# Attention over 4096 pixels: maxima redistributed over the passes of chunk 0, statistics turned one tile earlier, low halves shared with POOL

**Profile.** The page is one execution under the profiler, slowest core; times in us unless marked ns, Lnnn a source line. Parts: engine busy times, 40 slices in busy tenths (PEclk is TensorE's granted clock), DMA queues, the critical chain, the costliest instruction groups (busy, mean ns, idle before and its releaser), DMA issues.

```text
span 427.3 us, 10639 instructions; the slowest of 8 cores (425.8 to 427.3 us)
## 1 busy us (share of the span) xinstructions
PE 413.1 (97%) x3368; PEld 272.6 (64%) x3368; DVE 365.8 (86%) x625; ACT 318.9 (75%) x619; POOL 64.4 (15%) x69
## 2 busy tenths in 40 slices
PE   8989898999999999999999999999999999999995
PEld 7654555556666666666666666666666666766664
DVE  5959779999878999899989998899889999966655
ACT  3867797769877777777777677768777777788893
POOL 6523664332311010000000010001000100000000
PEclk9999999999999999999999999999999999999998
DMA  7801000000000010002000110001000200020201
GB/s 187 250 5 30 28 2 3 0 2 3 2 2 0 22 57 2 2 2 75 2 2 3 37 38 2 3 21 55 2 2 2 75 2 1 2 50 27 76 0 38
DMA packets 9732, 11.87 MB, mean 28 GB/s; under 512 B 3646, under 2 KB 4752, under 8 KB 9680
## 3 DMA queue, kind: packets, MB, share of 16 engines
q1 hardware_dynamic: 9492, 11.01, 9.1%
q10 hardware_dynamic: 188, 0.19, 0.2%
HBM read 7.81 MB, written 3.15 MB: 26 GB/s over the span
## 4 chain that ended last, share of the span: by engine, by line
PE 85%; DVE 5%; issue 3%; SPq 2%; DMA 2%; ACT 1%; POOL 0%; DVEq 0%; ACTq 0%; POOLq 0%
PE acc_bank L674 29%; PE s_bank L649 12%; PE s_bank L636 12%; PE m_bank L546 12%; PE s_bank L637 12%; DVE part_max L991 3%; DMA x_stage<-x_parts 2%; SPq L365 2%; PE y_bank L724 1%; PE y_bank L722 1%; PE y_bank L723 1%; PE y_bank L710 1%; DVE p_lo L1105 1%; ACT p_hi L890 0%; PE acc_bank L567 0%
## 5 line engine op out<-in xcount | busy, mean ns | idle before, releaser
L890 ACT ACTIVATE p_hi<-s_bank 128x512 f16<-128x512 f32 x255 | 151.5, 594 | 84.6 <-PE s_bank L649 84.6
L1105 DVE TENSOR_TENSOR p_lo<-s_bank,p_hi 128x512 f16<-128x512 f32 x247 | 169.3, 685 | 38.0 <-ACT s_bank L898 36.1
L991 DVE TENSOR_REDUCE part_max<-m_bank 128x1 f32<-128x512 f32 x256 | 172.4, 681 | 7.5 <-PE m_bank L546 7.1
L898 ACT ACTIVATE s_bank<-s_bank 128x512 f32<-128x512 f32 x247 | 147.5, 597 | 0.0
L674 PE MATMUL acc_bank<-v_ops,p_hi 128*128 128x193 f16 x1024 | 146.9, 246 | 0.2
L674 PE MATMUL acc_bank<-v_ops,p_lo 128*128 128x97 f16 x1024 | 140.8, 207 | 1.4 <-POOL p_lo L456 1.3
L674 PEld LDWEIGHTS acc_bank<-v_ops,p_lo 128*128 128x128 f16 x1024 | 98.7, 97 | 17.9 <-issue 6.5
L674 PEld LDWEIGHTS acc_bank<-v_ops,p_hi 128*128 128x128 f16 x1024 | 100.0, 98 | 14.3 <-issue 1.2
L546 PE MATMUL m_bank<-q_hi,k_hi 96*128 96x512 f16 x256 | 97.2, 380 | 4.9 <-DVE part_max L991 4.1
L649 PE MATMUL s_bank<-k_hi,q_hi 98*128 98x512 f16 x255 | 97.0, 380 | 0.0
L636 PE MATMUL s_bank<-k_lo,q_hi 96*128 96x512 f16 x255 | 96.7, 379 | 0.0
(11 more groups left out here) (167 smaller groups left out, 269.5 us busy)
## 6 DMA issues: line engine op xcount, KB each, us to landing
x_stage<-x_parts SPq DMA_DIRECT2D x16, 256.0 KB, 7.9
y_sb<-x SPq DMA_DIRECT2D x8, 384.0 KB, 3.5
y<-y_sb SPq DMA_DIRECT2D x14, 192.0 KB, 2.2
y<-y_sb SPq DMA_DIRECT2D x4, 96.0 KB, 1.9
k_hi<-max_rows SPq DMA_DIRECT2D x20, 1.0 KB, 2.0
k_hi<-k_hi SPq DMA_DIRECT2D x2, 96.0 KB, 2.2
w_in<-w_parts ACTq DMA_DIRECT2D x1, 144.0 KB, 3.2
w_in<-w_parts SPq DMA_DIRECT2D x1, 144.0 KB, 3.4
```

Of the source, the lines that this page charges most:

```text
L890: nc.scalar.activation(p_hi[:, g % P_RING, :], s, ACT.Exp, bias=P_SHIFT, scale=exp_scale)
L898: nc.scalar.activation(full, s, ACT.Exp, bias=P_SHIFT, scale=exp_scale).then_inc(p_done, 1)
L991: nc.vector.tensor_reduce(part_max[:, kt, qb:qb + 1], m_bank[number % M_RING][:, :], axis=AX.X, op=ALU.max).then_inc(max_taken, 1)
L1105: nc.vector.tensor_tensor(p_lo[:, g % P_RING, :], s_bank[g % S_RING][:, :], p_hi[:, g % P_RING, :], ALU.subtract).then_inc(p_lo_done, 1)
```

**Starting point.**

| what | value |
|---|---|
| time, median of 3 runs | 429.64 us (429.37 to 429.78) |
| span of the profiled execution, slowest core | 427.3 us |
| spans of the eight cores | 425.8 to 427.3 us |
| PE busy | 413.1 us (97%) |
| DVE busy | 365.8 us (86%) |
| ACT busy | 318.9 us (75%) |
| POOL busy | 64.4 us (15%) |
| low half on DVE (line 1105) | x247, mean 685 ns |
| low half on POOL (line 456) | x8, mean 1153 ns |
| maximum on DVE (line 991) | x256, mean 681 ns |

**Computes.**

```python
# x: (8, 192, 64, 64); LATENT = 96, N = 4096
t = einsum('bchw,oc->bohw', x, Wt) + bt
Q, V, K = t[:, :96], t[:, 96:192], t[:, 192:]          # each (b, 96, 4096)
score = einsum('bcq,bck->bqk', Q, K) / sqrt(96)
index = softmax(score, axis=1)                         # over the queries, for each key
out = einsum('bcq,bqk->bck', V, index)
out = einsum('bchw,oc->bohw', out, Wd) + bd
return out + x
```

**Patch.** Three things are changed. The maxima of later passes are no longer spread evenly over the pairs of tiles of chunk 0: the four pairs of pass 0 get 3, 5, 6 and 6 of them (14 in all before), and the ten following pairs get the other 32 (38 before); within a pair they are spread over both tiles. The transpose of the statistics stands ahead of the projection of k1, and the spreading of them ahead of that of k2. POOL makes the low half of tiles 9, 13, 17, 21, 25 and 29 besides 0 to 7; its program is reordered for that, and its wait for the maxima of pass 1 ahead of tile 1 is gone.

```diff
--- before.py
+++ after.py
@@ -108,12 +108,17 @@
 
 
 
+    FIRST_RATES = (3, 5, 6, 6)
     EARLY_MAXES = 4
     AHEAD = 2
     MAX_AT = [{} for _ in PASSES]
     early = [(p, n) for p in range(1, FIRST) for n in range(BASE[p + 1] - BASE[p])] + [(FIRST, n) for n in range(MAXES)]
     early = early[EARLY_MAXES:]
     early_pairs = [(p, r) for p in range(FIRST) for r in range(0, BASE[p + 1] - BASE[p], 2)][:-AHEAD]
+    for pair, rate in enumerate(FIRST_RATES):
+        MAX_AT[0][2 * pair] = early[:rate]
+        early = early[rate:]
+    early_pairs = early_pairs[BASE[1] // 2:]
     for i, (p, r) in enumerate(early_pairs):
         MAX_AT[p][r] = early[i * len(early) // len(early_pairs):(i + 1) * len(early) // len(early_pairs)]
     for p in range(FIRST - 1, LAST_PASS - 1):
@@ -127,10 +132,11 @@
     def maxima_at(p, r):
 
         due = MAX_AT[p].get(r - r % 2, ())
-        return due[r % 2:r % 2 + 1], due[2 + r % 2:3] if r % 2 == 0 else due[3:]
-
-
-    POOL_LO = list(range(BASE[1]))
+        half = (len(due) + 3) // 2
+        return due[r % 2:r % 2 + 1], due[2:half] if r % 2 == 0 else due[max(half, 2):]
+
+
+    POOL_LO = [*range(BASE[1]), *range(BASE[1] + 1, BASE[FIRST], 4)]
 
     TURN_AT = [QT - 8] * LAST_PASS + [6]
     PROJECT_AT = [[QT - 5, QT - 1]] * LAST_PASS + [[10, 13]]
@@ -469,8 +475,6 @@
             copy_lo("q", 3)
             copied_v_lo(1)
             pool_lo(0)
-
-            pool.wait_ge(max_rows_done, 4)
             pool_lo(1)
             pool_lo(2)
             copied_v_lo(2)
@@ -480,20 +484,24 @@
             copied_v_lo(3)
             pool_lo(6)
             pool_lo(7)
+            copy_lo("q", 4)
+            pool_lo(9)
+            copied_v_lo(4)
             first_parts(0)
-            copy_lo("q", 4)
-            copied_v_lo(4)
             copy_lo("q", 5)
             copy_lo("q", 6)
+            pool_lo(13)
             copied_v_lo(5)
             copy_lo("q", 7)
             pool.wait_ge(wd_landed, 16)
             pool.wait_ge(scale_step, V_POWER_KNOWN)
             nc.gpsimd.tensor_tensor(wd_in[0:L, :], wd_in[0:L, :], v_power[0:L, :].broadcast_to([L, C]), ALU.mult)\
                 .then_inc(wd_scaled, 1)
+            pool_lo(17)
             first_parts(1)
             copied_v_lo(6)
             copy_lo("k", 1)
+            pool_lo(21)
             copied_v_lo(7)
             pool.wait_ge(first_joined, FIRST - 1)
             pool.wait_ge(factor_done, 1)
@@ -501,10 +509,12 @@
                                     acc_first[:, :, :, 0:L + 1].rearrange("p f s v -> p (f s) v"),
                                     first_factor[:, :].unsqueeze(2).broadcast_to([P, (FIRST - 1) * KT, L + 1]),
                                     ALU.mult).then_inc(first_joined, 1)
+            pool_lo(25)
             pool.wait_ge(wd_scaled, 1)
             pool.wait_ge(wd_hi_done, 1)
             nc.gpsimd.tensor_tensor(wd_lo[:, :], wd_in[:, :], wd_hi[:, :], ALU.subtract).then_inc(wd_done, 1)
             copy_lo("k", 2)
+            pool_lo(29)
             copy_lo("k", 3)
 
             for c in range(CHUNKS - 1):
@@ -726,11 +736,12 @@
             pe.wait_ge(columns_set, 1)
             multiply_ones(WARM)
             for kind, i in (("k", 0), ("q", 0), ("v", 0), ("q", 1), ("v", 1), ("q", 2), ("v", 2), ("q", 3), ("v", 3),
-                            ("q", 4), ("v", 4), ("q", 5), ("v", 5), ("k", 1)):
+                            ("q", 4), ("v", 4), ("q", 5), ("v", 5)):
                 make_tile(kind, i)
             turn_stats()
+            make_tile("k", 1)
+            spread_stats()
             make_tile("k", 2)
-            spread_stats()
             make_tile("q", 6)
             make_tile("v", 6)
             turn_v(0)
```

**Outcome.** Change in run time: -0.33%.

The changed kernel takes 428.11 us (median of 7 runs, 427.6 to 428.43) against 429.57 us for the kernel before (428.82 to 429.78): the ratio is 0.9967, 95% interval 0.9956 to 0.9979. It is 1.5 us faster, where 4.6 us had been forecast; 428.11 us lies above the range.

The account below looks back on a forecast made before the run. DVE was taken to bound passes 1 and 2 of chunk 0, with PE the bound after the change. 4.8 - 1.3 + 1.3 + 0.6 = 5.4 us, discounted to 4.6 us, gave 425.0 us, range 422.9 to 427.3 us.

Parts of the forecast that it names:

- That about 4.8 us can be had in passes 1 and 2, as DVE sets the pace there: Chunk 0, tiles 8 to 31: DVE's 3.62 us per tile pair gives way to PE's 3.05 us, saving 4.8 us net.
- twelve pairs: Tiles 8 to 31: each of twelve pairs falls from 3.62 to 3.05 us, 6.8 us before about 2 us taken back.
- That both reliefs count in that stretch: Passes 1 and 2: six maxima moved and six low halves given to POOL cut DVE's pair to about 2.8 us.
- pass 0 as + 1.3 - 1.3 us: Pass 0: six more maxima add 1.3 us on PE, and losing PE's wait for POOL takes off 1.27 us.
- the 1.27 us in which PE waited for POOL: Pass 0: PE's wait for POOL's second low half, held back by the wait for the second maxima, goes.
- That statistics turned earlier save 0.6 us: Ahead of the first maximum: turning the statistics one tile earlier removes a 0.62 us wait.
- That chunks 1 to 7 neither add nor take back: Chunks 1 to 7: bound by PE throughout, so the change neither adds nor takes back time there.

**Why the prediction was wrong: pass 0 had no room for six more maxima.**

**Main cause.** The change moves six maxima from the 24 tiles of passes 1 and 2 into the 8 tiles of pass 0. There each costs as much as it saves later. With only the count of pass 0 put back to 14, tiles 0 to 8 took 13.38 us instead of 16.92 us and tiles 8 to 32 took 44.07 us instead of 40.28 us: 3.54 us paid, 3.79 us won, 0.25 us net. The measured gain of 1.5 us (ratio 0.9967, 0.9956 to 0.9979), where 4.6 us had been forecast, is the difference of large terms, and not the 4.8 us that passes 1 and 2 were to save.

**That about 4.8 us can be had in passes 1 and 2, as DVE sets the pace there: near in size, and partly by luck.** The 24 tiles take 40.28 us instead of 44.69 us, 4.4 us less. But DVE did not set the pace alone: with POOL's six tiles and the maxima in place, DVE was busy for 3.1 us less, the stretch was only 1.04 us shorter, and PE's share of the chain of waits rose from about 64% to 84%. The rates of the prediction, 0.6 us on DVE for each low half and each maximum and 0.22 us on PE for each maximum above two in a pair of tiles, put that relief at about 3 us. And it counted twelve pairs, where the last two hold two maxima each and took 2.80 and 2.78 us both before and after (within 0.01 us), so all of the 4.4 us comes from ten pairs.

**That both reliefs count in that stretch: wrong for the low halves.** With the maxima alone (POOL's six tiles back on DVE) the stretch was 4.09 us shorter than before, with both 4.41 us, so POOL's share is 0.32 us beside the moved maxima. A pair of tiles took 2.8 us with two maxima, 2.97 us at best with three, as PE's own rate has it, and 3.81 us at best with four, whether POOL made one of its low halves or not. So what matters is whether a pair holds a fourth maximum. A low half that leaves DVE frees DVE only; a maximum that leaves takes 0.22 us of PE with it and one more exchange through the two banks, which is the likely reason; no run here changes the number of banks. In the text written ahead of the experiments I had expected 41 us for the kernel with POOL's tiles and the old maxima; it took 43.65 us, so I had made a mistake of the same kind a second time.

**The step that failed: pass 0 as + 1.3 - 1.3 us.** The prediction charged six maxima at PE's 0.22 us each, counted on DVE's idle time, and took off the 1.27 us in which PE waited for POOL. Tiles 0 to 8 grew by 3.12 us instead of nothing. Two terms were mis-sized: the six maxima cost 3.54 us instead of 1.3 us, and all else in the change took 0.42 us off that stretch (13.80 to 13.38 us) instead of 1.3 us.

- A maximum in pass 0 costs 0.59 us, about DVE's time for one. There are two banks, so PE may run only two ahead. In the changed kernel it stops for DVE seven times there (the first just ahead of tile 0), 2.8 us in all, against three times and 1.4 us with the old count, and the reductions are 45.5% of the chain of waits, against 19.6%. DVE's busy time in the stretch grew by 3.48 us and its idle time hardly changed (1.8 and 1.9 us). In the kernel before DVE was idle there for 3.0 us, 2.5 us of it waiting for PE's products, and that was no room. The cost can be added up as an estimate: six matmuls at 0.22 us are 1.3 us, four new stops of 0.22 us are 0.9 us, another 0.16 us for each of them (see the last section) is 0.6 us, and the stop behind the held instruction below grew from 0.83 to 1.34 us, 0.5 us: 3.3 of the 3.5 us. With the 20 reductions of pass 0 cut to half their columns, every matmul and wait as they were, tiles 0 to 8 took 15.59 us, 1.3 us less, and the reductions fell to 2.7% of the chain.
- The wait for POOL was for the most part exchanged. Free of its own wait, POOL made its next two low halves 1.6 us earlier, and the second of DVE's two small instructions that write the maxima of a pass as fp16 halves (128x4) was held by them: 0.97 to 0.99 us instead of 0.16 us, ended 0.02 us after POOL's. The reductions queued behind it, and PE waited 1.34 us for one of them at nearly the time at which it had waited 1.27 us for POOL. With POOL's wait put back into the changed kernel the instruction took 0.16 us again and tiles 0 to 8 took 16.63 us, 0.29 us less. With 14 maxima in pass 0 the same hold cost PE 0.83 us only, and that is where up to 0.4 us was won. The Trainium skill, in "SBUF — State Buffer", section "Who interferes with whom", states that a DVE instruction with two inputs in SBUF contends with a GpSimd instruction that reads SBUF, and that the ports the two engines share are an exclusive lock. The trace agrees: the instruction has two inputs in SBUF and waits, while reductions out of PSUM keep their 0.68 us beside POOL's low halves. POOL's help with low halves therefore does not slow DVE's own here, but it does slow DVE's smallest instructions, on which the next pass depends.

**That statistics turned earlier save 0.6 us: wrong.** The 0.62 us wait ahead of the first maximum was there on all eight cores, and went on all. But the projection of k1, 1.2 us of PE, has moved behind the transpose to fill it, and PE now waits ahead of the transpose instead (0.46 us on the slowest core). From the statistics to the first maximum it takes 5.90 us after, where six of eight cores needed 5.41 us before. The two longest cores needed 6.8 us, since PE, held by a late piece of x, came to the transpose 1.7 us or more after the statistics were complete; they need 5.90 us after, too. On the slowest core the first maximum starts at 32.15 us after and at 32.11 us before. With k1's projection put ahead of the transpose again the time did not move (ratio 0.9964, 0.9948 to 0.998, against 0.9967).

**The sum of the slowest core.** From core 3 before to core 6 after: statistics to first maximum -0.9 us, pass 0 +3.1 us, passes 1 and 2 -4.4 us, the rest unchanged, that is -2.2 us. The statistics were complete 0.9 us later (their last reduction starts at 26.25 instead of 25.32 us; over the cores it is 25.1 to 26.3 us before and 25.6 to 26.3 us after). That leaves -1.3 us at tile 32, beside -1.4 us in the spans.

**That chunks 1 to 7 neither add nor take back: right.** From tile 32 to the end it took 326.3 us before and 326.2 us after.

**What stays open.** Tiles 8 to 32 still hold waits of PE for the banks (1.7 us in the kernel after); a third bank or another order was not tried. With 14 maxima in pass 0, the new spreading over the pairs and within them makes that stretch 0.4 us longer than the old one; which of the two does it is not shown.

**What to carry to other kernels.**

An engine's idle time is room for more work only if it isn't waiting for its partner in a short ring: with two banks between PE and DVE, one more product cost here the longer of the two services in a crowded stage, and moving it from one crowded stage to another was nearly a zero sum. Price both ends of a move at the same rate until a row shows otherwise, and ask of two reliefs for one engine what the second is worth when the first is in place. Before taking a wait out of GpSimd's program, look at which small VectorE instructions it kept clear of.

**What the hardware showed beyond the expected.**

- A POOL subtraction of 1.16 us holds a 128x4 DVE instruction until it ends: 0.16 us became 0.97 to 0.99 us. One of another form with a single tensor input, a tensor_scalar from SBUF to SBUF, takes 0.17 us alone and took 1.07 us beside POOL's q_lo (0.64 us at that place before, where it met less of it). The same tensor_scalar took 0.17 us where it started some 0.1 us before the end of a POOL instruction, and 0.69 us where half-width reductions brought it there 0.66 us before that end.
- A matmul of 512 columns adds 0.22 us to PE's chain when it follows another, and 0.38 us when PE had stopped for it, so each stop costs about 0.16 us on top of the idle time that the waits list. The ends of matmuls are modelled, but the starts say the same: with POOL's wait put back, two such matmuls with a listed idle time of 0.21 us between them started 0.59 us apart, 0.37 us more than 0.22 us.
- The stretches between the same tiles repeat within 0.04 us over the eight cores, while the last reduction of the statistics starts up to 1.2 us later on one core than on another; the differences of 0.3 us above can only be read from the first.
